# A four-stage graph network on one core: loads and conversions reordered at the start, and x1 transposed in place

## The diff under test

The loads are issued in another order and in smaller pieces: the adjacency in four quarters, each with its semaphore, x_all and the state of graphs 1 to 3 graph by graph. PE runs twelve products on the constant tile `mean_of`, and the first graph's messages go quarter by quarter. DVE's weight preparation is split into three groups, placed between the first state remainders; the remainders and high parts of graphs 1 to 3 follow the state of the graph before. The folding of the attention vectors moves to before the second graph's gate product. `x1_turn` transposes `x_all` itself; the tile `x1N`, its loads and its semaphore are gone, and SyncE only stores in that part.

```diff
@@ -100,7 +100,7 @@
 
 
         edge = wide("edge", [NT, N])
-        x1N, x1T = wide("x1N", [NT, D]), wide("x1T", [N])
+        x1T = wide("x1T", [N])
         ex, rl, x2pre = wide("ex", [NT, D]), wide("rl", [NT, D]), wide("x2pre", [NT, D])
         x2T, uT, gN = wide("x2T", [N]), wide("uT", [N]), wide("gN", [NT, D])
         x2N = wide("x2N", [NT, D])
@@ -159,15 +159,16 @@
             return [sem(n) for n in names.split()]
 
 
-        (keep_loaded, gate_weights_loaded, temp_loaded, adjN_loaded, x_0_loaded, x_first_loaded,
-         x_rest_loaded, stored, x1_moved) = sems(
-            "keep_loaded gate_weights_loaded temp_loaded adjN_loaded x_0_loaded x_first_loaded "
-            "x_rest_loaded stored x1_moved")
-        adjT_loaded = [sem("adjT_loaded0"), sem("adjT_loaded1")]
+        (keep_loaded, gate_weights_loaded, temp_loaded, adjN_loaded, x_0_loaded, x_1_loaded,
+         x_rest_loaded, stored) = sems(
+            "keep_loaded gate_weights_loaded temp_loaded adjN_loaded x_0_loaded x_1_loaded "
+            "x_rest_loaded stored")
+        x_first_loaded = [sem("x_2_loaded"), sem("x_3_loaded")]
+        adjT_loaded = [sem(f"adjT_loaded{j}") for j in range(NT)]
         state_loaded = [sem(f"state_loaded{s}") for s in range(S)]
-        (biases_ready, rows_ready, folded_ready, folded_copied, weights_step, adj_hi_ready,
+        (biases_ready, rows_ready, folded_ready, folded_copied, weights_step, temp_read, constant_ready, adj_hi_ready,
          adj_lo_ready, adj2_ready, adj2_copied, mask_step) = sems(
-            "biases_ready rows_ready folded_ready folded_copied weights_step adj_hi_ready "
+            "biases_ready rows_ready folded_ready folded_copied weights_step temp_read constant_ready adj_hi_ready "
             "adj_lo_ready adj2_ready adj2_copied mask_step")
 
 
@@ -245,7 +246,6 @@
                 group_steps(group)
             group_steps(GROUPS - 1, final=True)
 
-        LAG = 4
         turn = [0]
 
         def of_graph(pair):
@@ -272,16 +272,17 @@
         @block.sync
         def _(sp):
             sp.dma_start(x_all[:, 0:1], x_nat[:, 0:1]).then_inc(x_0_loaded, 16)
-            for half in range(2):
-                two = slice(2 * half, 2 * half + 2)
-                sp.dma_start(adjT[:, two, :], adj_tr[:, two, :]).then_inc(adjT_loaded[half], 16)
+            for j in range(NT):
+                sp.dma_start(adjT[:, j, :], adj_tr[:, j, :]).then_inc(adjT_loaded[j], 16)
             sp.dma_start(keep[:, :], keep_pack).then_inc(keep_loaded, 16)
             gates_end, end = TEMP["w5T"][1], TEMP["w_gatT"][1]
             sp.dma_start(temp[:, 0:gates_end], temp_pack[:, 0:gates_end]).then_inc(gate_weights_loaded, 16)
             sp.dma_start(hT[0], x_tr[:, 0, :]).then_inc(state_loaded[0], 16)
-            sp.dma_start(x_all[:, 1:S], x_nat[:, 1:S]).then_inc(x_first_loaded, 16)
+            sp.dma_start(x_all[:, 1:2], x_nat[:, 1:2]).then_inc(x_1_loaded, 16)
+            sp.dma_start(hT[1], x_tr[:, 1, :]).then_inc(state_loaded[1], 16)
             sp.dma_start(temp[:, gates_end:end], temp_pack[:, gates_end:end]).then_inc(temp_loaded, 16)
-            for s in range(1, S):
+            for s in range(2, S):
+                sp.dma_start(x_all[:, s:s + 1], x_nat[:, s:s + 1]).then_inc(x_first_loaded[s - 2], 16)
                 sp.dma_start(hT[s], x_tr[:, s, :]).then_inc(state_loaded[s], 16)
             sp.dma_start(edge[:, :, :], adj_nat).then_inc(adjN_loaded, 16)
             for g in range(1, GROUPS):
@@ -294,22 +295,11 @@
                     sp.dma_start(hT[s], x_tr[:, bass.ds(g * S + s, 1),
                         :].rearrange("p a n -> p (a n)")).then_inc(state_loaded[s], 16)
 
-            def bring(b):
-
-                sp.wait_ge(x1_done, b + 2)
-                wait(sp, x1_turned, b)
-                sp.dma_start(x1N[:, :, :], one(b)).then_inc(x1_moved, 16)
-
             def store(b):
                 sp.wait_ge(norm_done[3], b + 1)
                 sp.dma_start(out[:, bass.ds(b, 1)], x_all[:, bass.ds(b, 1)]).then_inc(stored, 16)
 
-            for b in range(LAG + 1):
-                bring(b)
-            with sp.Fori(LAG + 1, B, 1) as b:
-                bring(b)
-                store(b - LAG - 1)
-            with sp.Fori(B - LAG - 1, B, 1) as b:
+            with sp.Fori(0, B, 1) as b:
                 store(b)
             sp.wait_ge(stored, 16 * B)
 
@@ -348,11 +338,27 @@
                 mm(bank[7][:, 0:2], w["w_gatT"], a_src_dst, start=True,
                         stop=True).then_inc(folded_ready, 1)
 
-            pe.wait_ge(adj_hi_ready, 2)
-            pe.wait_ge(adj_lo_ready, 2)
+            pe.wait_ge(constant_ready, 1)
+            for _ in range(12):
+                mm(bank[7][:, 0:P], mean_of[:, :], mean_of[:, :], start=True, stop=True)
+
+            def first_messages():
+
+                pe.wait_ge(hN_hi_ready, 1)
+                pe.wait_ge(hN_lo_ready, 1)
+                for j in range(NT):
+                    pe.wait_ge(adj_hi_ready, j + 1)
+                    mm(ps_m[0][:, :], hN[:, 0, 0, j, :], adjT_hi[:, j, :], start=(j == 0), stop=False)
+                    mm(ps_m[0][:, :], hN[:, 0, 1, j, :], adjT_hi[:, j, :], start=False, stop=False)
+                    pe.wait_ge(adj_lo_ready, j + 1)
+                    last = mm(ps_m[0][:, :], hN[:, 0, 0, j, :], adjT_lo[:, j, :], start=False, stop=(j == NT - 1))
+                last.then_inc(m_ready, 1)
 
             def messages(slot):
 
+                if isinstance(slot.q, int) and slot.q == 0:
+                    first_messages()
+                    return
                 wait(pe, hN_hi_ready, slot.q + 1)
                 wait(pe, hN_lo_ready, slot.q + 1)
                 by_adj(ps_m[slot.i][:, :], hN[:, slot.s, 0], hN[:, slot.s, 1], adjT_hi,
@@ -366,8 +372,7 @@
             def state_part(slot):
 
                 if isinstance(slot.q, int) and slot.q == 0:
-                    fold_attention()
-                    pe.wait_ge(weights_step, 4)
+                    pe.wait_ge(weights_step, 2)
                 wait(pe, h_hi_ready, slot.q + 1)
                 wait(pe, h_lo_ready, slot.q + 1)
                 gate_mm(ps_zr[slot.i][:, :], u3_hi[:, :], u3_lo[:, :], hT_hi[:, slot.i], hT_lo[:,
@@ -375,7 +380,9 @@
 
             def z_sum(slot):
                 if isinstance(slot.q, int) and slot.q == 0:
-                    pe.wait_ge(folded_copied, 1)
+                    pe.wait_ge(weights_step, 3)
+                if isinstance(slot.q, int) and slot.q == 1:
+                    fold_attention()
                 wait(pe, m_hi_ready, slot.q + 1)
                 wait(pe, m_lo_ready, slot.q + 1)
                 gate_mm(ps_zr[slot.i][:, :], w3_hi[:, :], w3_lo[:, :], mT_hi[:, slot.i], mT_lo[:,
@@ -387,11 +394,18 @@
 
             def r_sum(slot):
 
+                if isinstance(slot.q, int) and slot.q == 0:
+                    pe.wait_ge(weights_step, 4)
+                    pe.wait_ge(temp_read, 1)
+                if isinstance(slot.q, int) and slot.q == 1:
+                    pe.wait_ge(folded_copied, 1)
                 wait(pe, tz_ready, slot.q + 1)
                 gate_mm(ps_zr[slot.i][:, :], w43_hi[:, :], w43_lo[:, :], mT_hi[:, slot.i], mT_lo[:,
                     slot.i], False, True).then_inc(r_ready, 1)
 
             def candidate_sum(slot):
+                if isinstance(slot.q, int) and slot.q == 0:
+                    pe.wait_ge(weights_step, 5)
                 wait(pe, rh_hi_ready, slot.q + 1)
                 wait(pe, rh_lo_ready, slot.q + 1)
                 split_mm(ps_h[slot.i][:, :], u5_hi[:, :], u5_lo[:, :], rh_hi[:, slot.i], rh_lo[:,
@@ -425,9 +439,9 @@
 
 
             def x1_turn(b):
-                wait(pe, x1_moved, 16 * b + 16)
+                wait(pe, x1_done, b + 2)
                 wait(pe, u_copied, b - 2)
-                transposes(B1, flat_(x1N)).then_inc(x1_turned, 1)
+                transposes(B1, flat_(one(b))).then_inc(x1_turned, 1)
 
             def near_row(b):
 
@@ -560,18 +574,16 @@
 
             act.wait_ge(x_0_loaded, 16)
             copy(hN[:, 0, 0], x_all[:, 0]).then_inc(hN_hi_ready, 1)
-            for half in range(2):
-                two = slice(2 * half, 2 * half + 2)
-                act.wait_ge(adjT_loaded[half], 16)
-                copy(adjT_hi[:, two, :], adjT[:, two, :]).then_inc(adj_hi_ready, 1)
-            act.wait_ge(x_first_loaded, 16)
-            for s in range(1, S):
-                copy(hN[:, s, 0], x_all[:, s]).then_inc(hN_hi_ready, 1)
-            act.wait_ge(biases_ready, 1)
+            for j in range(NT):
+                act.wait_ge(adjT_loaded[j], 16)
+                copy(adjT_hi[:, j, :], adjT[:, j, :]).then_inc(adj_hi_ready, 1)
 
             def state_high(slot):
                 wait(act, state_loaded[slot.s], 16 * slot.group + 16)
                 copy(hT_hi[:, slot.i], hT[slot.s]).then_inc(h_hi_ready, 1)
+                if isinstance(slot.q, int) and slot.q < S - 1:
```

(128 more changed lines are left out.)

## The computation

```python
def gated(h):                      # 5 steps of a gated recurrent unit over the graph
    for _ in range(5):
        m = einsum('nm,bmd->bnd', adj, h)            # messages
        av = concat([m, m], -1)
        u3 = h @ u3_w.T + u3_b
        z = sigmoid(av @ w3_w.T + w3_b + u3)
        r = sigmoid(av @ w4_w.T + w4_b + u3)
        hv = tanh(av @ w5_w.T + w5_b + (r * h @ u5_w.T + u5_b))
        h = (1 - z) * h + z * hv
    return h
x = layernorm(x + gated(x))                          # x1
x = layernorm(x + elu(softmax(masked leaky scores of x @ W) @ (x @ W)))
x = layernorm(x + chebyshev(adj, x, order 3) weighted by weight_1)
x = layernorm(x + sigmoid(softmax(leaky(normalised pair scores * adj + adj)) gathered x))
```

## Baseline

| What | Value |
| --- | --- |
| median of 3 runs | 976.82 us (975.95 to 977.62) |
| profiled execution, its own time / span | 973.92 us / 972.1 us |
| busy PE / PEld / DVE / ACT / POOL | 909.5 / 783.6 / 837.0 / 671.9 / 95.5 us |
| mean granted TensorE clock | 0.982 of full speed |
| first slice (24.3 us of 40 slices): PE / DVE / ACT | 4 / 5 / 3 tenths busy |
| first slice: moved by DMA | 350 GB/s |
| load of x_all for graphs 1 to 3 | 768 KB, 8.2 us from issue to landing |
| load x1N from x_all | 16 of 256 KB, 2.3 us each |

### One profiled run, no edit

How to read it: one execution, slowest core, us unless ns; L and a number is a source line. 1 busy time by engine, 2 the same in 40 slices (tenths; PEclk the granted TensorE clock), 3 DMA queues, 4 the chain that set the end, 5 groups by cost and what they waited for, 6 DMA issues and landing times.

```text
span 972.1 us, 16285 instructions
## 1 busy us (share of the span) xinstructions
PE 909.5 (94%) x5206; PEld 783.6 (81%) x5206; DVE 837.0 (86%) x2523; ACT 671.9 (69%) x1239; POOL 95.5 (10%) x100
## 2 busy tenths in 40 slices
PE   4999999999999999999999698899999999999872
PEld 3888888888888888888888458799999999999762
DVE  5788888888898888888888676999999999999873
ACT  3666666666666666666666366788888888888654
POOL 0000000000000000000000001222222222222210
PEclk9999999999999999999999799999999999999996
DMA  9000001000010000010000000000000000000000
GB/s 350 1 0 0 0 12 33 0 1 0 0 32 11 0 0 0 22 33 1 0 0 0 11 12 22 13 1 34 33 23 24 23 24 23 24 23 12 12 23 22
DMA packets 8551, 20.74 MB, mean 21 GB/s; under 512 B 944, under 2 KB 944, under 8 KB 7984
## 3 DMA queue, kind: packets, MB, share of 16 engines
q1 hardware_dynamic: 8496, 20.06, 5.6%
HBM read 11.67 MB, written 4.19 MB: 16 GB/s over the span
## 4 chain that ended last, share of the span: by engine, by line
PE 59%; DVE 31%; issue 5%; ACT 4%; DMA 1%; POOL 0%; POOLq 0%; SPq 0%; ACTq 0%; DVEq 0%
PE bank L330 8%; PE bank L333 8%; PE bank L331 8%; PE bank L362 6%; PE bank L364 6%; PE bank L363 6%; PE bank L338 4%; PE bank L325 4%; PE bank L323 4%; PE bank L324 4%; DVE edge L1054 3%; DVE stats L807 3%; DVE state L965 3%; DVE state L944 3%; DVE edge L1039 3%
## 5 line engine op out<-in xcount | busy, mean ns | idle before, releaser
L330 PE MATMUL bank<-adjT_hi,hN 128*128 128x512 f32 x384 | 152.0, 396 | 14.6 <-DVE adjT_lo L726 9.9
L331 PE MATMUL bank<-adjT_lo,hN 128*128 128x512 f32 x384 | 150.3, 391 | 0.0
L1085 POOL TENSOR_TENSOR rstd<-var_eps,minus_half 128x4 f32<-128x4 f32 x64 | 66.0, 1032 | 758.9 <-DVE var_eps L822 738.2
L588 ACT ACTIVATE work<-bank,bias_r 128x512 f32<-128x512 f32 x80 | 55.2, 690 | 109.3 <-PE bank L364 109.3
L333 PE MATMUL bank<-adjT_hi,hN 128*128 128x512 f32 x384 | 103.0, 390 | 0.0
L330 PEld LDWEIGHTS bank<-adjT_hi,hN 128*128 128x128 f32 x384 | 72.7, 189 | 29.6 <-issue 15.0
L559 ACT ACTIVATE mT_hi<-bank 128x512 fp32r<-128x512 f32 x80 | 47.9, 599 | 55.9 <-PE bank L333 55.9
L331 PEld LDWEIGHTS bank<-adjT_lo,hN 128*128 128x128 f32 x384 | 72.7, 189 | 14.7
L333 PEld LDWEIGHTS bank<-adjT_hi,hN 128*128 128x128 f32 x384 | 72.1, 188 | 15.2
L546 PE MATMUL bank<-yN,edge 128*128 128x128 f32 x512 | 63.2, 283 | 20.5 <-ACT yN L702 20.4
L546 PEld LDWEIGHTS bank<-yN,edge 128*128 128x128 f32 x512 | 60.2, 197 | 24.2 <-ACT yN L702 24.2
(11 more groups left out here) (163 smaller groups left out, 2311.3 us busy)
## 6 DMA issues: line engine op xcount, KB each, us to landing
state<-x_tr SPq DMA_DIRECT2D x16, 256.0 KB, 2.8
x1N<-x_all SPq DMA_DIRECT2D x16, 256.0 KB, 2.3
out<-x_all SPq DMA_DIRECT2D x16, 256.0 KB, 2.0
x_all<-x_nat SPq DMA_DIRECT2D x3, 1024.0 KB, 14.6
adjT<-adj_tr SPq DMA_DIRECT2D x2, 512.0 KB, 5.1
edge<-adj_nat SPq DMA_DIRECT2D x1, 1024.0 KB, 10.6
x_all<-x_nat SPq DMA_DIRECT2D x1, 768.0 KB, 8.2
work<-temp_pack SPq DMA_DIRECT2D x1, 512.0 KB, 8.5
```

What stands on the lines that cost most here:

```text
L330: mm(psum, xN_hi[:, j, :], aT_hi[:, j, :], start=(j == 0), stop=False)
L331: mm(psum, xN_hi[:, j, :], aT_lo[:, j, :], start=False, stop=False)
L1085: nc.gpsimd.tensor_tensor(rstd[i][:, :], var_eps[i][:, :], minus_half[:, :], ALU.pow).then_inc(rstd_ready[i], 1)
```

## Timing with the edit

Change in run time: -0.48%.

The kernel now takes 972.88 us (median of 10 runs, 969.64 to 974.33); the kernel before, on the same chips, 977.17 us (10 runs, 974.38 to 980.03). The ratio is 0.9952 with a 95% interval of 0.9936 to 0.9968: faster by 4.3 us in the medians. The forecast was 971.5 us, 969.5 to 974.3.

The account below looks back on a forecast made before the run. Arrival and conversion, not TensorE, were taken to bound the start. Messages 6 us earlier, less 0.73 us for folding products, net 5.3 us; quarters, constant products and x1 copies added nothing. Forecast 971.5 us, range 969.5 to 974.3.

Parts of the forecast that it names:

- What bounds the start, and that it stays to the end: At the start arrival and conversion limit, not TensorE; what PE's steady run from 17.52 us starts earlier should stay.
- The loads: The 768 KB load gated ACT at 11.97 us; x_1, its first third, would be there 1.5 us earlier, near 10.5 us.
- The size of the earlier start: Second graph's messages, needing only x_1 and its two conversions, start near 12.2 us instead of 18.29 us, 6 us earlier.
- The folding products: Three products on PE move into its running stretch and give back 0.73 us of the earlier start.
- Quarters and constant products add nothing: They shorten PE's first messages, but the next wait, for state and x_1, swallows that; nothing added.
- The x1 copies are worth nothing: Second half: idle before x1's transposes is 1.1 us, all issue; removing the copies is worth about zero.
- The other side, three stalls of DVE behind the Chebyshev load and the folded product: After 12.2 us, three 2.66 us stalls with slow first messages would cost the 5.3 us and give 979 us.

## Afterwards

### Why the prediction was right in its time, and wrong in part of its reason

The main cause of the 4.3 us is the order of work at the start, on DVE and ACT above all. Before, DVE made all weights, the Chebyshev sums and three graphs' remainders before the first graph's state remainder, for which PE stood 2.66 us, until 17.52 us; now it makes the state's remainder at 11.90 us instead of 16.69 us, the second graph's messages start 4.78 us earlier, and PE does not stop again in the first 30 us. With only the rest of the weights and the Chebyshev sums put back in front the kernel took 976.93 us against 976.46 us for the kernel before; with the loads as before and only the conversions of graphs 1 to 3 put back in front, 976.41 us. Both blocks had to move. By the traces the blocks themselves delay the first state product by 2.7 and 2.2 us; the rest of each loss, 1.4 and about 2.2 us, is PE running at half its granted clock after a pause of over 5 us.

PE's own order has a part in it. The folding products given back, the start comes 4.05 us earlier, and the 2.66 us wait is all that DVE and ACT could remove with PE's first products as they were. The other 1.39 us are there because PE now begins the first messages with the first quarter of the adjacency, so that they no longer stand in the way: before, PE was done with them at 14.13 us, and now the state product follows at 12.74 us. This part is worked out from the two traces; no run took it back by itself.

- **What bounds the start, and that it stays to the end.** Right. The prediction said that PE waits for conversions there and that what its steady run starts earlier is kept. The first state that PE transposes for the next step came 4.06 us earlier, the gated layer's last state remainder, near 535 us, 4.05 us, and the medians differ by 4.3 us.
- **The loads.** Wrong, and the failed step of the reasoning: it held that the 768 KB load gated ACT, and dated the new start from x_1, the first third of that load, arriving 1.5 us earlier, near 10.5 us. x_1 landed at 11.79 us, only 0.2 us before the 11.95 us of the whole load in the kernel before. With the new loads alone the kernel took 979.16 us against 977.71 us (ratio 1.0003, 0.9988 to 1.0019); with the old loads and the new order of operations 973.63 us (0.9956). ACT's wait for that load was real, but what PE waited for was DVE. That the loads are worth up to about 1 us isn't excluded: with the old ones the second graph's messages started 1.09 us later than in the kernel after, in a trace whose loads landed late.
- **The size of the earlier start.** Forecast 6 us (the second graph's messages at 12.2 us), measured 4.78 us (13.51 us). The sum counted x_1's arrival, too early by 1.3 us, and three conversions (one after the other they give 12.4 us, not 12.2). It left out that the state's load lets ACT begin only at 11.16 us, that DVE, from 8.28 us on, has 2.0 us of adjacency remainders and about 1.7 us of short weight operations before it is free for the state at 11.90 us, and that PE runs the first state product, 0.77 us, ahead of these messages. Here the forecast of 5.3 us and the 4.05 us of the traces part; the interval of the ratio, 3.1 to 6.3 us, holds both, so the time alone couldn't show the wrong term.
- **The folding products.** Right: 0.73 us given back, 4.78 us at the second messages against 4.05 us at the fourth.
- **Quarters and constant products add nothing.** Right for the products: without them the kernel took 971.83 us, and the state product started at 12.74 us with and without. Loading in quarters is covered by the run with the old loads, which kept the gain (0.9956). Computing the first messages quarter by quarter was not undone by itself, and the forecast needed it: with these messages ending past 14 us, as before, nothing could have started at 12.2 us.
- **The x1 copies are worth nothing.** Right within the measurement: x1 in place alone, 976.80 us against 977.71 us (0.9993, 0.9978 to 1.0009), and PE's idle time before these transposes stayed at 1.1 us, all issue.
- **The other side, three stalls of DVE behind the Chebyshev load and the folded product that would have cost the whole gain.** It did not come: in the first 30 us PE waits four times, the last time before 12.74 us. It comes close to true when the order is wrong: with the weights in front PE stood 5.03 us, and was then granted half its clock.

Work that nobody needs yet costs when it stands in an in-order queue ahead of work that PE needs. With the weights put back in front, DVE's input for the state was ready at 11.71 us and was taken up at 14.63 us. The Trainium skill, "PSUM — Partial Sum Buffer", section "Engine vs sequencer instructions", says that the queues of ScalarE, VectorE and GpSimdE are strict FIFO; the trace agrees, by these 2.92 us. The Trainium skill, "Perfetto Trace Analysis", section "DMA Optimizations", says that splitting DMAs may let the whole finish sooner where the DMA engines are generally idle. Here they were not (with the new loads alone their busy share was 1.00 or more from 11.2 to 18.9 us), and the split and reordered loads alone gained nothing (1.0003).

### What to carry to other kernels

At a kernel's start, list for each in-order engine what stands ahead of the first operation that PE waits for, and move everything else behind it, on all the engines of that chain at once: undoing one of two blocks cost the whole gain here. Earlier or smaller loads gained nothing here while DVE, which needs them after ACT, had other work in front. Products that only warm TensorE were worth nothing here, since PE waited for data right after them.

### What the hardware showed that was not expected

- After an idle stretch TensorE did not always keep its clock. Idle 2.66 us (before) and 1.82 us (after), the next 128x512 products followed each other by 0.23 us; idle 5.03 us (weights in front), the granted clock was 0.50 from 15.4 to 18.5 us, the 1.2 GHz level, and the products took 0.63 us. But with the new loads alone an idle time of 2.33 us was enough (0.50 from 18.9 to 21.0 us); there PE's products had run slowly until about 15 us (before: until 13 us). So the length of the pause alone does not decide it.
- At the very start the granted clock is no guide: before, the window from 9.8 to 11.0 us reads 1.00, but its products take 0.63 us, as at 0.50 later. The Trainium skill, "TensorE: Matmul & The Clock Gate", section "What's actually happening", has the slow clock as the default that activity releases; the 0.63 us products at the start agree.
- The first loads vary by over a microsecond between executions: by the same load program ACT could take up the adjacency's second half at 7.45 us in the kernel before and at 8.99 us in the changed kernel with its loads put back.
